# A graph layer on one core: relative destinations spread by a DMA, iota and coefficients read from PSUM

## The edit

The relative destinations of two steps are no longer loaded into one partition and spread by a matmul: the DMA writes them to all 128 partitions, and L926 reads them from SBUF as bf16. The bank that the matmul wrote now holds an fp32 iota and the coefficients, copied there once; `hot` (L890), `weighted` (L942) and `picks` (L952) read them there. Some banks of the setup and the tail move to make room.

```diff
-        rel_row = sb("rel_row", [1, 2, 2 * GE], BF16)
+        rel_all = sb("rel_all", [P, 2, 2 * GE], BF16)
...
-        psTail = [[bank[0], bank[1]], [bank[2], bank[3]]]
+        psTail = [[bank[0], bank[1]], [bank[2], bank[4]]]
+        iota_p, coef_p = bank[3][:, 0:P], bank[3][:, P:P + D]
...
-                    sp.dma_start(rel_row[0:1, r // 2, 0:n * GE],
-                                 rel_dram[bass.ds(e0, n), :].rearrange("g e -> (g e)").rearrange("(a e) -> a e", a=1)).then_inc(rel_in[r // 2], 16)
+                    sp.dma_start(rel_all[:, r // 2, 0:n * GE],
+                                 rel_dram[bass.ds(e0, n), :].rearrange("g e -> (g e)").rearrange("(a e) -> a e", a=1).to_broadcast([P, n * GE])).then_inc(rel_in[r // 2], 16)
...
-                    pe.wait_ge(rel_in[r // 2], use * 16)
-                    late(pe, onehot_ready, s)
-                    pe.matmul(psRel[:, :], ones_b[0:1, :], rel_row[0:1, r // 2, h * GE:h * GE + GE],
-                              start=True, stop=True).then_inc(rel_spread, 1)
...
+            nc.vector.tensor_copy(coef_p, coef_b[:, :])
...
-            coef_j = coef_b[:, :].rearrange("p (a f) -> p a f", a=1).to_broadcast([P, J, D])
-            iota_j = iota_b[:, 0:NBK].rearrange("p (a b) -> p a b", a=1).to_broadcast([P, J, NBK])
+            link(nc.vector.tensor_copy(iota_p, iota_n[:, :]))
+            coef_j = coef_p.rearrange("p (a f) -> p a f", a=1).to_broadcast([P, J, D])
+            iota_j = iota_p[:, 0:NBK].rearrange("p (a b) -> p a b", a=1).to_broadcast([P, J, NBK])
...
-                    dve.wait_ge(rel_spread, s + 1)
+                    dve.wait_ge(rel_in[u % RING // 2], (i * (UNROLL // RING) + u // RING + 1) * 16)
                     late(dve, x_made, s - 1)
-                    nc.vector.tensor_scalar(onehot[:, h, :], psRel[:, :], part[:, 0:1], None, ALU.is_equal).then_inc(onehot_ready, 1)
+                    nc.vector.tensor_scalar(onehot[:, h, :], rel_all[:, u % RING // 2, h * GE:h * GE + GE], part[:, 0:1], None, ALU.is_equal).then_inc(onehot_ready, 1)
...
-                return nc.vector.tensor_tensor(to, iota_n[:, :].rearrange("p (a n) -> p a n", a=1).to_broadcast(shape),
+                return nc.vector.tensor_tensor(to, iota_p.rearrange("p (a n) -> p a n", a=1).to_broadcast(shape),
                                                low.to_broadcast(shape), ALU.is_equal)
```

More of the change, by code:

```diff
@@ L83, in node_sums_kernel @@
         part = sb("part", [P, 1])
-        iota_b = sb("iota_b", [P, P], BF16)
         ident = sb("ident", [P, P])
@@ L226, in node_sums_kernel @@
         h2_made = sem("h2_made")
-        rel_spread = sem("rel_spread")
         onehot_ready = sem("onehot_ready")
@@ L556, in _ @@
                 for j in range(J):
-                    m = pe.transpose(bank[t][:, j * P:j * P + n], src4f[0:n, t, j::J], ident[0:n, 0:n])
+                    m = pe.transpose(bank[t + t // 3][:, j * P:j * P + n], src4f[0:n, t, j::J], ident[0:n, 0:n])
                 m.then_inc(src_turned, 1)
@@ L673, in _ @@
             pe.wait_ge(x_ready, NG)
-            pe.matmul(psX[:, 0:2], ones_f[:, :], viol[:, :], start=True, stop=True).then_inc(viol_made, 1)
+            pe.wait_ge(part_counted, PARTS)
+            pe.matmul(psRank[:, 0:2], ones_f[:, :], viol[:, :], start=True, stop=True).then_inc(viol_made, 1)
             pe.wait_ge(sum_kept, TAIL)
@@ L722, in _ @@
                 nc.scalar.copy(srcT[:, t * P * J:t * P * J + n * J].rearrange("p (g j) -> p j g", j=J),
-                               bank[t][:, :].rearrange("p (j g) -> p j g", j=J)[:, :, 0:n]).then_inc(src_back, 1)
+                               bank[t + t // 3][:, :].rearrange("p (j g) -> p j g", j=J)[:, :, 0:n]).then_inc(src_back, 1)
             for b in range(28, NB, 14):
@@ L848, in _ @@
             nc.vector.tensor_scalar(ident[:, :], iota_n[:, :], part[:, 0:1], None, ALU.is_equal).then_inc(consts, 1)
-            nc.vector.tensor_copy(iota_b[:, :], iota_n[:, :])
             nc.vector.tensor_scalar(earlier[:, :], iota_n[:, :], part[:, 0:1], None, ALU.is_gt)
@@ L1044, in _ @@
             dve.wait_ge(viol_made, 1)
-            nc.vector.tensor_reduce(limits[0:1, 2 * PARTS:2 * PARTS + 1], psX[0:1, 0:2], AX.X, ALU.max)
+            nc.vector.tensor_reduce(limits[0:1, 2 * PARTS:2 * PARTS + 1], psRank[0:1, 0:2], AX.X, ALU.max)
             link(nc.vector.tensor_reduce(limits[0:1, PARTS:2 * PARTS], counts[0:1, :, 0:NB - 1], AX.X, ALU.min))
```

## The program it belongs to

```python
# x (12500, 64), src, dst (200000,), dst sorted, edge_attr (200000, 64), all fp32 or int32
hidden = tanh(edge_attr @ W1 + b1) @ W2 + b2
msg    = x[dst] * hidden
attn   = exp(msg @ coef)
num    = segment_sum(msg * attn, src, N)
den    = segment_sum(attn, src, N)
y      = x + where(den > 0, num / den, num)
out    = (y - mean(y)) / sqrt(var(y) + 1e-5)      # along the 64 features
```

## The kernel as it stood

| | |
|---|---|
| median of 3 runs (lowest to highest) | 2319.56 us (2296.25 to 2322.49) |
| profiled execution, time and span | 2301.51 us, 2298.3 us |
| busy: PE, DVE, ACT, POOL | 85%, 68%, 43%, 73% |
| first and last start of a scatter (L509) | 58.2 us, 2153.1 us |
| duration of a scatter, min / median / max | 963 / 967 / 1595 ns |
| chain that ended last | POOL L509 62%, issue 23%, PE 7% |
| idle time of DVE before L923 until a scatter landed | 432.6 us |
| 700 to 1200 us: scatters, PE busy, DVE busy, granted clock | 371, 461.36, 357.80 us, 0.88 |
| 1700 to 2120 us: the same | 304, 388.30, 317.68 us, 0.97 |
| L942 (weighted), L931 (message), each 128x256 fp32 | 418 ns, 420 ns |
| L602, PE, spreads the destinations over 128 partitions | 0.39 us |

### Its profile

One profiled execution on the slowest core, in us unless ns is written; L12 is line 12 of the kernel. 1 busy time (PEld: TensorE's weight loads), 2 busy tenths in 40 slices (PEclk: granted clock), 3 DMA queues, 4 the chain that ended last, 5 costly groups with the idle time before them and its releaser, 6 DMA issues.

```text
span 2298.3 us, 56401 instructions
## 1 busy us (share of the span) xinstructions
PE 1963.9 (85%) x15969; PEld 1461.7 (64%) x15969; DVE 1573.7 (68%) x3590; ACT 985.8 (43%) x3870; POOL 1681.9 (73%) x1620
## 2 busy tenths in 40 slices
PE   2888778878799999999989998989988999888485
PEld 1555545545577777777756776766766887676474
DVE  4865555555677777767666876776857787776496
ACT  2644444443444444434443544443434444344055
POOL 1777777777777777777777777777777777777443
PEclk9988898897889888889888988998979999999798
DMA  5222222223433333333333333343423333332253
GB/s 145 67 72 71 65 72 65 65 72 87 127 97 96 92 101 93 95 97 102 82 92 86 102 102 88 99 104 88 106 68 102 99 104 106 96 94 61 82 136 82
DMA packets 273484, 210.20 MB, mean 91 GB/s; under 512 B 121373, under 2 KB 247409, under 8 KB 273408
## 3 DMA queue, kind: packets, MB, share of 16 engines
q1 hardware_dynamic: 203535, 147.96, 25.5%
q0 software_dynamic: 50048, 52.95, 7.2%
q10 hardware_dynamic: 19825, 8.39, 1.6%
HBM read 132.24 MB, written 76.88 MB: 91 GB/s over the span
## 4 chain that ended last, share of the span: by engine, by line
POOL 62%; issue 23%; PE 7%; DVE 4%; DMA 2%; ACT 1%; POOLq 1%; DVEq 0%; ACTq 0%; SPq 0%
POOL scattered_rows L509 62%; DVE index_f L952 2%; DMA scattered_rows<-rows,slot 2%; PE bank L656 1%; PE bank L611 1%; PE bank L625 1%; PE bank L632 1%; PE bank L619 1%; ACT rows L757 1%; PE bank L602 1%; PE bank L590 0%; PE bank L588 0%; PE bank L598 0%; POOLq L506 0%; PE bank L576 0%
## 5 line engine op out<-in xcount | busy, mean ns | idle before, releaser
L509 POOL DMA_INDIRECT scattered_rows<-rows,slot x1564 | 1619.2, 1035 | 526.2 <-issue 472.6
L923 DVE TENSOR_REDUCE slot<-bank 128x4 uint32<-128x396 f32 x391 | 222.4, 569 | 491.4 <-DMA scattered_rows<-rows,slot 432.6
L632 PEld LDWEIGHTS bank<-back_all,index_f 128*128 128x128 f32 x2940 | 405.6, 208 | 50.9 <-issue 31.8
L632 PE MATMUL bank<-back_all,index_f 128*128 128x65 f32 x2940 | 398.5, 287 | 17.2 <-DVE acc L960 17.2
L757 ACT ACTIVATE rows<-rows 128x64 f32<-128x64 f32 x1564 | 411.6, 337 | 0.1
L737 ACT COPY edT<-bank 128x256 f32<-128x256 f32 x391 | 145.4, 372 | 609.0 <-PE bank L598 606.0
L741 ACT COPY xg<-bank 128x256 f32<-128x256 f32 x391 | 145.6, 372 | 555.2 <-PE bank L619 546.4
L611 PEld LDWEIGHTS bank<-W2d,h 128*128 128x128 f32 x1564 | 230.7, 212 | 132.3 <-issue 127.2
L611 PE MATMUL bank<-W2d,h 128*128 128x128 f32 x1564 | 312.3, 328 | 0.0
L625 PE MATMUL bank<-edT,W1d 128*128 128x256 f32 x782 | 301.0, 470 | 0.5 <-ACT edT L737 0.5
L926 DVE TENSOR_SCALAR onehot<-bank,part 128x512 bf16<-128x512 f32 x391 | 290.6, 743 | 9.0 <-PE bank L602 8.9
(11 more groups left out here) (114 smaller groups left out, 2945.3 us busy)
## 6 DMA issues: line engine op xcount, KB each, us to landing
ed<-in_edge_attr SPq DMA_DIRECT2D x390, 128.0 KB
back_all<-scattered_rows SPq DMA_DIRECT2D x294, 165.0 KB, 2.4
scattered_rows<-rows,slot POOLq DMA_INDIRECT x1564
scattered_rows<-zero SPq DMA_DIRECT2D x33, 396.0 KB
index_i<-scattered_rows SPq DMA_DIRECT2D x98, 132.0 KB, 2.1
win<-in_x SPq DMA_DIRECT2D x391, 32.0 KB
scattered_rows<-zero ACTq DMA_DIRECT2D x5, 693.0 KB, 13.7
rel_row<-relative_dst SPq DMA_DIRECT2D x195, 2.0 KB
```

What stands on the lines that cost most here:

```text
L509: nc.gpsimd.indirect_dma_start(out=rows_dram[:, :], out_offset=bass.IndirectOffsetOnAxis(ap=slot[:, v, j:j + 1], axis=0), in_=rows[:, v, j ...
L632: m = pe.matmul(psSums[u % 2][:, 0:ACC], pick0[:, u % PR, k, :], back0[:, u, k, 0:ACC], start=(k == 0), stop=(k == CAP[c] - 1))
L923: nc.vector.tensor_reduce(slot[:, u, :], psRank[:, 0:J * NBK].rearrange("p (j b) -> p j b", j=J), AX.X, ALU.max).then_inc(slot_ready, 1)
```

## Forecast, written ahead of the run

The prediction took GpSimd's indirect scatters to bound the kernel before and after: 2319 us less 95 to 100, plus a few for the last stage, gives 2220 us, range 2188 to 2262.

## On the chip

New time over old: 0.942, so faster.

The kernel takes 2184.40 us (median of 4 runs, 2180.98 to 2185.84) against 2321.02 (2296.25 to 2326.68): a ratio of 0.942, 95% interval 0.937 to 0.948, 136.6 us less. The profiled execution took 2180.98 us with a span of 2178.0.

The account below looks back on a forecast made before the run.

Parts of the forecast that it names:

- GpSimd's scatters set the length of the steps: Between 58.2 and 2153.1 us: GpSimd, issuing 1,564 indirect scatters, sets the pace, with 62% of the span on them.
- a possible next limit late in the steps: Last stage of the steps: PE, busy about 5.1 us of each 5.5 us step, may become the next limit; a few us.
- what stretches a scatter: Scatters starting inside a VectorE instruction with two SBUF operands gain about its remaining time less 0.13 us; 106 us in all.
- 92 to 97 were forecast: Steps: PSUM operands for L952, L890 and L942 remove 97 us of stretches; L926 adds up to 5 us of new ones.
- the onehot from SBUF: L926 in each step: reading SBUF alone, estimated 0.3 us in place of 0.743, with up to 5 us of new stretches.
- The wide transfer of the destinations: Each pair of steps: it lands late, onehot waits, steps take 5.6 us instead of 5.36, some 2400 us; slower: 0.04.
- the tail, 3 us forecast: After the last scatter: the tail gains perhaps 3 us.
- the base that the sum was taken from: Whole kernel: the saving of 95 to 100 us is taken off 2319 us, plus a few for the last stage.
- random starts: Steps: with random starts at a period of 1.27 us, L952 costs 55 us, L890 29, L942 13, L899 and L904 some 4.

## Review

### Why the prediction was right in its mechanism and too small in its size

**What the change does to the time.** The main cause is that three VectorE instructions (hot, the one-hot of the blocks; weighted, message times coefficients; picks, the one-hot of the low bits) no longer read two SBUF operands, and so no longer hold up GpSimd's scatters, nor wait for GpSimd's arithmetic in the tail. With those three operands alone put back into SBUF the kernel took 2284.8 us against 2184.4: 100.4 of the 136.6 us. The mean scatter was then 1,016 ns against 969. The page "SBUF — State Buffer" of the Trainium skill, section "Who interferes with whom", says that such an instruction contends with a GpSimd instruction that reads SBUF, because its second input comes through a read interface that both share; by that rule the traces agree for a scatter that starts inside such an instruction and for both engines in the tail. In the other order they show no cost: picks that started during a scatter took 818 ns, as the others did.

**Right: GpSimd's scatters set the length of the steps.** In the profiled runs of nine versions the stage from the first to the last scatter was the sum of the scatters' durations plus 475.6 or 475.7 us, each time. PE, forecast as a possible next limit late in the steps, wasn't: between 1700 and 2040 us of the kernel after 267 scatters started, one every 1.27 us, which is an unstretched scatter and its gap.

**Right: what stretches a scatter.** The forecast read from a handful of pairs that a scatter is stretched only when it starts inside a VectorE instruction with two SBUF operands. Before, the scatters that started inside hot, weighted and picks had 102 us of extra time, the others 6, of which 5 beside the two other instructions of that kind. After, all have 4. With picks alone back in SBUF the kernel took 2242.5 us, with hot and weighted alone 2213.9, against 2184.4 with none of them. In the steps of the profiled runs the change saved 104.5 us where 92 to 97 were forecast.

**Right within a few us: the onehot from SBUF.** It takes 368 ns where 300 was estimated; 25 of the 62 scatters that start inside it are stretched by over 0.02 us, by 1.8 us in all, where up to 5 were allowed. The same page and section of the Trainium skill lets a tensor_scalar in a 2-port mode contend with GpSimd as well; these 1.8 us agree with that, though no run here shows the mode. The wide transfer of the destinations was never late enough to bind: VectorE has no idle time before the onehot, and GpSimd's gaps are unchanged.

**Wrong: the tail, 3 us forecast, 17.8 measured.** This is the term that was mis-sized most, and the forecast gave no reason for its 3 us. It had priced only scatters that VectorE holds up, and in the tail VectorE is also the one that waits: a picks with two SBUF operands that met a GpSimd operation did not end before it. Before, the tail's picks read

```profile
L952 DVE TENSOR_TENSOR index_f<-iota_n,index_i 128x512 f32<-128x512 f32 x98 | 88.5, 946 | 33.3 <-DMA index_i<-scattered_rows 33.3
```

and after the change their mean is 681 ns. Seven blocks took 8.75 us, with VectorE's picks the largest part of the chain of waits (35%); they take 6.98, and the chain has gone to PE's summing matmuls, which hold 63% of it. With picks put back in the tail alone the kernel took 2199.2 us, 14.8 more, and its tail 147.3 us against 127.4. The granted clock of the tail is 0.89 in both.

**Wrong: the base that the sum was taken from.** The stretches were read from a profiled run of 2301.5 us and taken off a median of 2319.6. The other runs before were longer, up to 2326.7, while those after spread over 5 us. Of the 136.6 us, 120.5 lie between the two profiled runs (104.5 in the steps and 17.8 in the tail, less 2.0 for a later start) and 16.1 between profiled run and median. The tail's 14.8 and these 16.1 make up 31 of the 37 us by which the gain (136.6) passed the forecast one (2319.6 less 2220, or 99.6). That the longer runs before had more stretches is inferred: the runs of versions with few stretches spread over 3 to 5 us (2180.98 to 2185.84, 2197.77 to 2200.49), those of versions with some 75 to 110 us of them over 10 to 30.

**Wrong: random starts.** The forecast priced each instruction as if scatters began at random beside it. That came near the sum before (101 of 106 us), but the price depends on how VectorE and GpSimd stand to each other. Put back alone, picks cost 37 us of stretches where the forecast had priced it at 55, and hot and weighted together 29 where it had 42. The widened transfer, put alone into the kernel before, saved 23.5 us (ratio 0.990, 0.985 to 0.995) with every VectorE instruction as long as it was: the scatters' stretches fell from 108 to 81 us, and the instruction that opens VectorE's step began less often at one place in the scatter's period (49 of 388 against 141). This was seen beside the gain and isn't shown as its cause. The forecast had counted that transfer only as a risk.

**What stays open.** With the three operands in SBUF, 35 us of the gain stay. The wide transfer alone gives 23.5 (12 to 35 by its interval), which may be most of them. To the kernel with the three operands in SBUF, PE's matmul put back gave 0.992 of the kernel before (0.989 to 0.994) where 0.986 stood without it (0.982 to 0.990), and an added VectorE instruction of 0.41 us did not lengthen it (0.981). These intervals lie too close for the rest to be divided. Why the wide transfer spreads VectorE's starts was not tried.

### What to carry to other kernels

Where GpSimd sets the end, look which VectorE instruction runs at the start of each of its longer instructions; an fp32 operand that never changes, an iota or a coefficient, read from a free PSUM bank cost VectorE nothing here and took 100 us off. Ask the question in both directions, as a VectorE instruction also waits for GpSimd's arithmetic. Where stretches depend on how two engines stand to each other, a change that touches neither can move the time by a per cent, and one profiled run isn't the median.

### What the runs showed of the hardware that was not expected

- A scatter of 967 ns that starts inside a VectorE tensor_tensor with two SBUF operands was lengthened by about the rest of that instruction, less 0.13 us, up to 1,595 ns in the kernel before. Where the scatter started first neither was lengthened: picks took 818 ns with and without.
- A tensor_reduce and a tensor_tensor with one PSUM operand lengthened none of the 464 scatters that started inside them in the kernel before.
- In the tail two picks took 2.85 us beside GpSimd operations of 1.30 and 1.46 us; with the iota read from PSUM they took 1.27, and the GpSimd operations 0.93 and 1.13.
- An additional 51 MB of DMA reads (183.09 against 132.24 MB) came with a kernel before that was faster by 1.0% (0.5 to 1.5%).
